# Local attention layers in 32-query blocks over 64 keys, one exponential for four heads, and Ln/Exp in place of pow

## The chip, the cores and the metric

The kernel runs on the 8 cores of one Trainium2 chip, each with its own batch half, without exchange between them. The metric is device microseconds of the slowest core. The engines of a core are PE (TensorE), DVE (VectorE), ACT (ScalarE), POOL (GpSimd) and SP, which issues the DMAs. They run side by side and wait for each other by semaphores.

## The reference, cut to what matters

Two blocks run one after the other. The change touches only the last part of the second, `_L1_ffn_ref`: six layers of local attention (16 heads of 64, window 32) and a GELU feed-forward layer.

```python
def local_attention(q, k, v):                    # w = WINDOW = 32, nw = n // 32
    bk2, bv2 = (look(bk), look(bv))              # a block's keys: the block before it and itself, 64
    mask = (it < jb) | (it > jb + w) | (jb == -1)
    sim = jnp.einsum('bhwie,bhwje->bhwij', bq, bk2) * QK_SCALE
    sim = jnp.where(mask, -jnp.finfo(sim.dtype).max, sim)
    attn = jax.nn.softmax(sim, -1)
    out = jnp.einsum('bhwij,bhwje->bhwie', attn, bv2)
...
q = l2norm(q) * qs                               # t / max(norm(t), 1e-12)
k = l2norm(k) * ksc
q = q * cos * scale + rotate_half(q) * sin * scale
k = k * cos * inv + rotate_half(k) * sin * inv
...
for i in range(DEPTH):                           # 6
    x = attn_layer(shift_tokens(x), Wqkv[i], q_scale[i], k_scale[i], Wo[i]) + x
    x = ffn_layer(shift_tokens(x), ln_g[i], ln_b[i], W1[i], b1[i], W2[i], b2[i]) + x
```

## The kernel before

All earlier stages are the same in both kernels. The last one, `windowed_layers` (line 264), works on 5 tiles of 128 tokens for 6 layers: 30 tiles. An item is a group of four heads of one tile (`NG` = 4 groups), so there are 120 items. Everything is fp32 but the masks.

The order is written out by hand: every engine runs the same loop `for i in rounds`, and in round i does one step for each of several items, the newest i, the others older by a fixed lag. Four rounds make a tile, and the feed-forward steps of a tile fall each in one of these four. Within a round each engine takes its steps in the order of its loop and waits for semaphores.

An item goes through these steps, with the lag in rounds. *Lag 0:* PE `project` (line 387) makes q and k of four heads in `psQK` (128 x 512) and v in `psV`; ACT `squares` (L540) and `evacuate_v` (L546); DVE `rotate` multiplies by the rotary tables into `tc` and `tsn` (L625, L629) and sums the squares into `ss` (L634); POOL `scale_qk` clamps `ss` (L745), adds `tc` and `tsn` for q (L749) and k (L751), takes the power -0.5 for `rn` (L756) and scales k (L759); q stays unscaled. *Lag 2 (ROT):* PE turns q and k (L412), ACT copies them to `qT` and `kT`. *Lag 3 (SCORE):* PE writes masks and scores to `psS` (L422, L428), in blocks of 64 queries over 96 keys; DVE takes the negated maximum (L639) and multiplies it by `rn` (L643, `nmax`); ACT takes four exponentials of 96 columns straight from `psS`, with `rn` as scale, `nmax` as bias and an accumulated sum (L562). *Lag 4 (SCALED):* DVE `invert` (L647), POOL `scale_p` (L739). *Lag 5 (TURN_P):* PE turns p (L439) into `psP`, DVE copies it (L661). *Lag 6 (WEIGH):* PE weighs v (L453), DVE copies the result (L654).

A tile's steps, with lags: Wo at 10 (Y, L464), the token shift at 11 (L473), statistics and normalisation at 12 (NORMED: DVE L674 to L683, POOL L772 and L774, PE L480), gate at 13 (L485), GELU at 14 on ACT (L580), up at 15 (L485, then DVE L694), the second product Y2 at 16 (L505, DVE L701). They share the bank `psF` (Y2 uses part of `psO`).

In a round ACT goes squares, GELU, v, features, q/k copies, exponentials. DVE goes invert, rotate with the sums of squares, Y2's add, `hT`, statistics, maxima, normalize, oT, prT, Wo's add, fnT. ScalarE's function tables are loaded where the function changes: before GELU (L580) and before the next exponential (L562).

## Time and profile before

| | us |
|---|---|
| median of 3 runs | 1682.3 (1679.2 to 1691.88) |
| profiled execution, its own time | 1684.4 |
| its span, slowest core (core 6) | 1682.6 |
| spans of the eight cores | 1658.8 to 1682.6 |
| PE / DVE / ACT / POOL busy, whole span | 1335.5 / 1147.8 / 840.5 / 720.8 |
| first and last start of an item's squares | 885.8, 1627.7 |

The page of the profile gives the span in forty slices of 42 us. The stage of the change fills the slices from the 22nd on; in them PE is busy eight or nine tenths, DVE seven or eight, ACT six or seven and POOL seven or eight. A busy PE there is a PE with something in its pipe, not one at its peak. Numbers with L are lines of the kernel before.

### The profile page before, as it was taken

What the parts mean: (1) busy time and instruction counts of PE and PEld (TensorE: products, weight loads), DVE (VectorE), ACT (ScalarE), POOL (GpSimd) and SP (SyncE); (2) the same over time, 40 slices, a digit from 0 to 9 for tenths busy, and PEclk for the clock granted to TensorE, in tenths of its full rate; (3) what the DMA queues carried; (4) which work ended last, traced back from release to release, by engine and by line L of the source; (5) the groups of instructions that cost most, each with busy time, mean ns of one, the idle gap of its engine ahead of it and who ended that gap; (6) DMA issues with size and microseconds to landing.
All of it is one profiled execution on the core that took longest, in us unless ns stands there. A gap on an engine that the chain in (4) does not pass through costs nothing. (4 is left out here: it accounts for less than half of the span.)

```text
span 1682.6 us, 35971 instructions; the slowest of 8 cores (1658.8 to 1682.6 us)
## 1 busy us (share of the span) xinstructions
PE 1335.5 (79%) x13281; PEld 899.1 (53%) x13281; DVE 1147.8 (68%) x2962; ACT 840.5 (50%) x2178; POOL 720.8 (43%) x963
## 2 busy tenths in 40 slices
PE   4369996568996813999948889889889889889886
PEld 3124443445664601566634666666666666666665
DVE  3458888577772472788816777777777777777773
ACT  1112121116664101677715667767767767667662
POOL 1213232011110120000018887778777877787771
PEclk9655555679997765799968999999999999999996
DMA  6130000000000004322131000100100100100000
GB/s 193 47 89 0 1 1 0 2 16 5 4 5 18 1 5 101 95 77 77 58 107 52 2 2 2 69 2 2 69 2 2 69 2 1 69 2 2 2 2 9
DMA packets 31005, 53.05 MB, mean 32 GB/s; under 512 B 8482, under 2 KB 23086, under 8 KB 29760
## 3 DMA queue, kind: packets, MB, share of 16 engines
q1 hardware_dynamic: 29872, 49.18, 9.5%
...
q8 instruction: 107, 1.75, 0.4%
...
## 5 line engine op out<-in xcount | busy, mean ns | idle before, releaser
L562 ACT ACTIVATE w_pr<-w_psS,w_nmax,w_rn 128x96 f32<-128x96 f32 x480 | 200.7, 427 | 183.2 <-DVE w_nmax L643 182.8
L756 POOL TENSOR_TENSOR w_rn<-w_ssm,w_half 128x8 f32<-128x8 f32 x120 | 207.8, 1731 | 0.0
L396 PE MATMUL w_psQK<-w_wqkv,w_xsT 128*128 128x512 f32 x240 | 135.8, 649 | 15.1 <-DMA w_scales<-scales_dram 11.3
L625 DVE TENSOR_TENSOR w_tc<-w_psQK,w_rot 128x256 f32<-128x256 f32 x240 | 100.6, 419 | 55.1 <-ACT w_sq L540 55.1
L402 PE MATMUL w_psV<-w_wqkv,w_xsT 128*96 128x256 f32 x480 | 137.0, 412 | 0.0
L1329 ACT ACTIVATE a_prT<-a_psE 128x512 f32<-128x512 f32 (+1 forms) x192 | 100.9, 578 | 61.0 <-PE a_psE L1172 59.7
L402 PEld LDWEIGHTS w_psV<-w_wqkv,w_xsT 128*96 128x96 f32 x480 | 85.3, 178 | 82.6 <-issue 67.0
L629 DVE TENSOR_TENSOR w_tsn<-w_psQK,w_rot 128x128 f32<-128x128 f32 x480 | 114.8, 281 | 0.0
L739 POOL TENSOR_TENSOR w_pr<-w_pr,w_rz 128x384 f32<-128x384 f32 x120 | 99.3, 827 | 18.0 <-DVE w_rz L647 18.0
L1600 DVE CUSTOM_DVE_ANT_0 c_z<-c_ps,c_bt 128x1024 f32<-128x1024 f32 x80 | 97.1, 1215 | 13.8 <-DMA c_bt<-bias 13.6
L731 POOL MEMSET w_kT<- 128x5376 f32 x1 | 4.6, 4578 | 235.4 <-POOLq L73 235.4
L1574 ACT ACTIVATE c_pr<-c_z,c_nmax 128x1024 f32<-128x1024 f32 x80 | 91.3, 1141 | 25.4 <-DVE c_nmax L1600 25.3
L453 PE MATMUL w_psO<-w_prT,w_v 96*64 96x64 f32 x1920 | 82.7, 228 | 18.6 <-DVE XNW L701 17.9
L562 ACT ACTIVATION_READ_ACCUMULATOR w_pr<-w_psS,w_nmax,w_rn 128x1 f32 x480 | 95.2, 198 | 0.0
L1517 PE MATMUL c_ps<-ident,c_pr 128*128 128x128 f32 x640 | 92.7, 291 | 0.0
L1517 PEld LDWEIGHTS c_ps<-ident,c_pr 128*128 128x128 f32 x640 | 72.9, 147 | 36.1 <-issue 32.8
L540 ACT ACTIVATE w_sq<-w_psQK 128x512 f32<-128x512 f32 x120 | 71.9, 599 | 38.1 <-PE w_psQK L396 37.8
L453 PEld LDWEIGHTS w_psO<-w_prT,w_v 96*64 96x64 f32 x1920 | 66.9, 138 | 41.8 <-issue 41.0
L647 DVE RECIPROCAL w_rz<-w_zs 128x4 f32<-128x4 f32 x120 | 21.0, 175 | 98.7 <-ACT w_pr L562 98.7
L751 POOL TENSOR_TENSOR w_kadd<-w_tc,w_tsn 128x256 f32<-128x256 f32 x120 | 87.1, 726 | 0.0
L749 POOL TENSOR_TENSOR w_qk<-w_tc,w_tsn 128x256 f32<-128x256 f32 x120 | 87.1, 726 | 0.0
L759 POOL TENSOR_TENSOR w_qk<-w_kadd,w_rn 128x256 f32<-128x256 f32 x120 | 73.7, 614 | 17.2
...
## 6 DMA issues: line engine op xcount, KB each, us to landing
...
qst<-a_rows SPq DMA_DIRECT2D x128, 2.2 KB
...
```

The costliest lines, as they stand in the source:

```text
L396: pe.matmul(psQK[:], xsT[:, WIN + t * P:WIN + (t + 1) * P], wqkv[:, b, u, 0:2 * GW], start=True, stop=True)\
L402: mm = pe.matmul(psV[0:KW, p * GW:(p + 1) * GW], xsT[:, at:at + KW], wqkv[:, b, u, 2 * GW:3 * GW], start=True, stop=True, skip_group_check ...
L453: mm = pe.matmul(psO[h % 2 * WD:(h % 2 + 1) * WD, h // 2 * P + p * HALF:h // 2 * P + (p + 1) * HALF], v[:, n % VR, p, h * WD:(h + 1) * WD] ...
L562: e = act.activation(pr[:, n % PRR, h, :], psS[:, h % 2, h // 2 * KW:(h // 2 + 1) * KW], ACT.Exp, bias=nmax[:, n % 2, h:h + 1], scale=rn[: ...
L625: dve.tensor_tensor(tc[:, n % 2, j], qkv[:, j], rot[:, b, t:t + 1, j, 0, :].broadcast_to([P, GH, WD]), ALU.mult)
L629: r = dve.tensor_tensor(tsn[:, n % 2, j, :, a], qkv[:, j, :, z], rot[:, b, t:t + 1, j, 1, a].broadcast_to([P, GH, 32]), ALU.mult)
L739: pool.tensor_tensor(part_, part_, rz[:, n % PRR].rearrange("p (h a) -> p h a", a=1).broadcast_to([P, GH, KW]), ALU.mult).then_inc(s["scal ...
L756: pool.tensor_tensor(rn[:, n % RNR], ssm[:, n % 2], half[:], ALU.pow).then_inc(s["rinv"], 1)
L1329: act.activation(prT[:, j % 2, u, 0:width], psE[n % BANKS][:, 0:width], ACT.Exp).then_inc(s["probs"], 1)
L1517: mm = pe.transpose(psT[k][:, j * P:(j + 1) * P], pr[:, n % RING, c:c + P], ident[:])
L1574: act.activation(pr[:, i % RING], z[:, i % 2], ACT.Exp, bias=nmax[:, i % 2:i % 2 + 1], scale=-1.0)\
L1600: dve.tensor_tensor_reduce(z[:, i % 2], psS(i), bt[:, h % 2, c:c + N], -1.0, 3.0e38, ALU.add, ALU.min, nmax[:, i % 2:i % 2 + 1]).then_inc( ...
```

## The change

Blocks are now 32 queries over 64 keys (`KW` = 64). A tile has four blocks; the 128 partitions of `psS` hold two head pairs by two blocks, and its columns the other two halves, so an item's scores are 256 columns wide instead of 384. There are 16 score products of 32 x 64 and 16 weighing products of 64 x 32 where there were eight and eight. q and k are copied in one step to `qkT`, v has 128 rows.

q is now scaled as k is. The norms of two items are handled together: POOL clamps (L768), ACT takes Ln and Exp with scale -0.5 (L558, L560), POOL refines that guess with four small operations (L785 to L791) and scales q and k in one operation of 512 columns (L804); q and k are added in one operation (L776).

DVE takes the negated maximum (L654) and adds it to the scores into SBUF (`below`, L658). One exponential of 256 columns (L572) follows, in the next round; DVE sums it (L666). p is turned into free columns of `psS` (L444). Both function tables are now loaded by hand, gelu's before GELU and the one with Ln and Exp right behind it. The lags grow by one. The last power, in the normalisation (L820), stays.

```diff
-    ROT, SCORE, SCALED, TURN_P, WEIGH = 2, 3, 4, 5, 6
-    FEATURES, Y, SHIFT, NORMED, GATE, GELU, UP, Y2 = -3, 10, 11, 12, 13, 14, 15, 16
+    ROT, SCORE, SCALED, TURN_P, WEIGH = 3, 4, 5, 6, 7
+    FEATURES, Y, SHIFT, NORMED, GATE, GELU, UP, Y2 = -2, 11, 12, 13, 14, 15, 16, 17
...
-                for a, p, c in np.ndindex(2, 2, 2):
-                    r = slice(c * WD, (c + 1) * WD)
-                    at = t * P + p * HALF
-                    mm = pe.matmul(psS[p * HALF:(p + 1) * HALF, c, a * KW:(a + 1) * KW],
-                                   qT[r, n % 2, a, p * HALF:(p + 1) * HALF], kT[r, u, a, at:at + KW],
+                for far, a, odd, c in np.ndindex(2, 2, 2, 2):
+                    r, g, at = slice(c * WD, (c + 1) * WD), 2 * a + odd, t * P + (2 * far + odd) * WIN
+                    mm = pe.matmul(psS[g * WIN:(g + 1) * WIN, c, far * KW:(far + 1) * KW],
+                                   qkT[r, u, a, WIN + at:2 * WIN + at], qkT[r, u, 2 + a, at:at + KW],
                                    start=False, stop=True, skip_group_check=True)
...
             def turn_p(n):
                 pe.wait_ge(s["scaled"], n + 1)
-                if n:
-                    pe.wait_ge(s["prT_sb"], n)
-                for h in range(GH):
-                    mm = pe.transpose(psP[0:KW, h * P:(h + 1) * P], pr[:, n % PRR, h, :], ident[:])
+                pe.wait_ge(s["shifted_s"], min(n + 2, items))
+                for c in range(2):
+                    mm = pe.transpose(psS[:, c, PT], pr[:, n % 2, c], ident[:])
...
+                if is_item(i - TURN_P):
+                    turn_p(i - TURN_P)
                 if is_item(i - ROT):
                     turn_qk(i - ROT)
...
-                if is_item(i - TURN_P):
-                    turn_p(i - TURN_P)
                 if is_item(i - WEIGH):
                     weigh(i - WEIGH)
+                if is_item(i):
+                    values(i)
...
+            def guess_norms(k):
+                act.wait_ge(s["clamped"], k + 1)
+                act.activation(logs[:, k % 2], ssm[:, k % 2], ACT.Ln).then_inc(s["logs"], 1)
+                act.wait_ge(s["logs"], k + 1)
+                act.activation(guess[:, k % 2], logs[:, k % 2], ACT.Exp, scale=-0.5).then_inc(s["guess"], 1)
...
             def exponentials(n):
-                for h in range(GH):
-                    e = act.activation(pr[:, n % PRR, h, :], psS[:, h % 2, h // 2 * KW:(h // 2 + 1) * KW], ACT.Exp,
-                                       bias=nmax[:, n % 2, h:h + 1], scale=rn[:, n % RNR, h:h + 1], accum_out=zs[:, n % PRR, h:h + 1])
-                e.then_inc(s["probs"], 1)
+                act.wait_ge(s["shifted_s"], n + 1)
+                if n >= 2:
+                    act.wait_ge(s["prT_ps"], n - 1)
+                act.activation(pr[:, n % 2], below[:, n % 2], ACT.Exp).then_inc(s["probs"], 1)
...
+                act.preload_act_table_set("gelu_and_others")
                 for c, (f0, fw) in enumerate(FC):
                     g = act.activation(gl[0:fw, c, :], pgate[0:fw, c * P:(c + 1) * P], ACT.Gelu,
                                        bias=b1[0:fw, T // WT % 2, 1, c:c + 1])
                 g.then_inc(s["gelu"], 1)
+                act.preload_act_table_set("natural_log_exp_and_others")
...
             for i in rounds:
+                if is_item(i - SCALED):
+                    exponentials(i - SCALED)
+                if is_pair(i - 2):
+                    guess_norms((i - 2) // 2)
                 if is_item(i):
                     squares(i)
```

POOL, from the normalisation's `w_rstd` on (a row names the tile that is written and those that are read). Before, to the end of what round i has and the next `w_pr`:

```order
L774 TENSOR_TENSOR w_rstd<-w_vr,w_half 128x1
L745 TENSOR_SCALAR w_ssm<-w_ss 128x8
L749 TENSOR_TENSOR w_qk<-w_tc,w_tsn 128x256
L751 TENSOR_TENSOR w_kadd<-w_tc,w_tsn 128x256
L756 TENSOR_TENSOR w_rn<-w_ssm,w_half 128x8
L759 TENSOR_TENSOR w_qk<-w_kadd,w_rn 128x256
L739 TENSOR_TENSOR w_pr<-w_pr,w_rz 128x384
```

and now:

```order
L820 TENSOR_TENSOR w_rstd<-w_vr,w_half 128x1
L776 TENSOR_TENSOR w_turned<-w_tc,w_tsn 128x512
L796 TENSOR_TENSOR w_pr<-w_pr,w_rz 128x256
L768 TENSOR_SCALAR w_ssm<-w_ss 128x16
L785 TENSOR_TENSOR w_gg<-w_guess 128x16
L787 TENSOR_TENSOR w_xgg<-w_gg,w_ssm 128x16
L789 TENSOR_SCALAR w_corr<-w_xgg 128x16
L791 TENSOR_TENSOR w_rn<-w_corr,w_guess 128x16
L804 TENSOR_TENSOR w_qk<-w_turned,w_rn 128x512
L776 TENSOR_TENSOR w_turned<-w_tc,w_tsn 128x512
```

The clamp `w_ssm` now stands behind the add of the round and `scale_p`, and the small operations on `w_guess` wait for ACT between them.

DVE in a round with the `w_hT` of a tile. Before, from the rotation on (`w_x` is Wo's add of the round before):

```order
L647 RECIPROCAL w_rz<-w_zs 128x4
L625 TENSOR_TENSOR w_tc<-w_psQK,w_rot 128x256
L629 TENSOR_TENSOR w_tsn<-w_psQK,w_rot 128x4x32 x2
L625 TENSOR_TENSOR w_tc<-w_psQK,w_rot 128x256
L629 TENSOR_TENSOR w_tsn<-w_psQK,w_rot 128x4x32 x2
L634 TENSOR_REDUCE w_ss<-w_sq 128x8
L694 SCALAR_TENSOR_TENSOR w_hT<-w_psF,w_b,w_gl 128x128 x2
```

and now:

```order
L687 COPY w_prT<-w_psS 128x256
L637 TENSOR_TENSOR w_tc<-w_psQK,w_rot 128x512
L640 TENSOR_TENSOR w_tsn<-w_psQK,w_rot 128x8x32 x2
L666 TENSOR_REDUCE w_zs<-w_pr 128x4
L654 TENSOR_REDUCE w_nmax<-w_psS 128x4
L658 TENSOR_TENSOR w_below<-w_psS,w_nmax 128x256
L673 RECIPROCAL w_rz<-w_zs 128x4
L719 SCALAR_TENSOR_TENSOR w_hT<-w_psF,w_b,w_gl 128x128 x2
```

The copy of prT moved from the round's end to its start, and `w_hT` from ahead of the maximum to behind it.

## Rows read from the trace of the kernel before

**Rows 1.** one tile, w_sq: the squares of an item, first and last start
```profile
L540 ACT ACTIVATE w_sq<-w_psQK x120: 597/599/604, 885.8 to 1627.7; 128x512 f32<-128x512 f32 x120
```

**Rows 2.** waits of the layers, 900 to 1620 us: total us, times, longest
```profile
ACT w_pr L562 <- DVE w_nmax L643: 177.8, 89, 2.8
...
DVE w_tc L625 <- ACT w_sq L540: 48.6, 109, 1.6
...
PE w_psF L473 <- DVE w_hT L694: 20.4, 26, 0.8
```

**Rows 3.** timeline of DVE, end of the maxima in five rounds: start us, us
```profile
1200.28 0.45 DVE L643 TENSOR_TENSOR w_nmax<-w_rawmax,w_rn 128x4 f32<-128x4 f32 x1
...
1206.35 0.16 DVE L643 TENSOR_TENSOR w_nmax<-w_rawmax,w_rn 128x4 f32<-128x4 f32 x1
...
1212.03 0.64 DVE L643 TENSOR_TENSOR w_nmax<-w_rawmax,w_rn 128x4 f32<-128x4 f32 x1
...
1217.62 0.55 DVE L643 TENSOR_TENSOR w_nmax<-w_rawmax,w_rn 128x4 f32<-128x4 f32 x1
...
1225.18 0.45 DVE L643 TENSOR_TENSOR w_nmax<-w_rawmax,w_rn 128x4 f32<-128x4 f32 x1
```

**Rows 4.** timeline of ACT and DVE in one round: start us, us
```profile
1212.70 0.43 ACT L562 ACTIVATE w_pr<-w_psS,w_nmax,w_rn 128x96 f32<-128x96 f32 x1 [1.29 <-DVE w_nmax L643]
...
1214.36 0.60 ACT L540 ACTIVATE w_sq<-w_psQK 128x512 f32<-128x512 f32 x1
...
1214.99 0.42 DVE L625 TENSOR_TENSOR w_tc<-w_psQK,w_rot 128x256 f32<-128x256 f32 x1 [0.31 <-ACT w_sq L540]
...
1216.45 0.68 DVE L634 TENSOR_REDUCE w_ss<-w_sq 128x8 f32<-128x512 f32 x1
...
1217.04 0.55 DVE L639 TENSOR_REDUCE w_rawmax<-w_psS 128x4 f32<-128x384 f32 x1
...
1218.18 1.28 ACT L562 ACT_TABLE_LOAD   x1
```

**Rows 5.** timeline of PE in the same round: start us, us
```profile
1212.68 1.02 PE L396 MATMUL w_psQK<-w_wqkv,w_xsT 128*128 128x512 f32 x2
...
1214.84 0.33 PE L422 MATMUL w_psS<-w_masks,w_identb 128*128 128x192 bf16 x2
...
1215.10 0.56 PE L428 MATMUL w_psS<-w_kT,w_qT 64*64 64x96 f32 x16
...
1215.59 0.64 PE L439 MATMUL w_psP<-ident,w_pr 128*96 128x128 f32 x4
...
1216.16 0.69 PE L453 MATMUL w_psO<-w_prT,w_v 96*64 96x64 f32 x16
...
1217.29 2.02 PE L464 MATMUL w_psF<-w_wo,w_oT 128*128 128x128 f32 x16 [0.44 <-ACT w_gl L580]
```

**Rows 6.** timeline of the normalisation's hand-over, 1205 to 1208 us
```profile
1205.98 0.23 POOL L772 TENSOR_SCALAR w_vr<-w_mv 128x1 f32<-128x1 f32 x1 [1.69 <-DVE w_mv L678]
...
1206.91 0.32 DVE L683 TENSOR_SCALAR w_fn<-w_x,w_mv,w_rstd 128x64 f32<-128x64 f32 x1 [0.41 <-POOL w_rstd L774]
```

**Rows 7.** groups by line and shape, POOL and DVE: busy us, mean ns of one
```profile
L756 POOL TENSOR_TENSOR w_rn<-w_ssm,w_half 128x8 f32<-128x8 f32 x120 | 207.8, 1731 | 0.0
...
L749 POOL TENSOR_TENSOR w_qk<-w_tc,w_tsn 128x256 f32<-128x256 f32 x120 | 87.1, 726 | 0.0
...
L759 POOL TENSOR_TENSOR w_qk<-w_kadd,w_rn 128x256 f32<-128x256 f32 x120 | 73.7, 614 | 17.2
...
L251 POOL TENSOR_TENSOR XW<-XW,pick_late 128x640 f32<-128x640 f32 x1 | 1.5, 1530 | 4.5 <-ACTq L229 4.5
...
L967 DVE TENSOR_TENSOR Cp_kvtok<-Cp_psV,Cp_bkv 128x512 f32<-128x512 f32 x2 | 1.4, 688 | 0.2 <-PE Cp_psV L911 0.2
...
L694 DVE SCALAR_TENSOR_TENSOR w_hT<-w_psF,w_b,w_gl 128x128 f32<-128x128 f32 x60 | 18.0, 342 | 6.5 <-PE w_psF L485 6.5
```

**Rows 8.** a stretch: us, PE, PEld, DVE, ACT, POOL busy (x), PEclk, DMA, GB/s
```profile
1233.05:1236.46 3.41, 3.41 (x11) 2.22 (x10) 3.41 (x11) 1.35 (x4) 3.41 (x2) 0.50 0.00 0
```

More of the change, by code:

```diff
@@ L49 @@
 HALF = P // 2
-KW = HALF + WIN
+KW = 2 * WIN
 FI = int(D * 4 * 2 / 3)
@@ L344, in is_item, with is_pair @@
             return 0 <= n < items
+        def is_pair(n):
+            return n % 2 == 0 and is_item(n)
         def is_tile(n):
@@ L397, in project, with values @@
                     .then_inc(s["qk_full"], 1)
+            def values(n):
+                T, u, t, b = place(n)
                 if n:
                     pe.wait_ge(s["v_sb"], n)
-                for p in range(2):
-                    at = t * P + p * HALF
-                    mm = pe.matmul(psV[0:KW, p * GW:(p + 1) * GW], xsT[:, at:at + KW], wqkv[:, b, u, 2 * GW:3 * GW],
+                for back in range(2):
+                    at = t * P + (1 - back) * WIN
+                    mm = pe.matmul(psV[:, back * GW:(back + 1) * GW], xsT[:, at:at + P], wqkv[:, b, u, 2 * GW:3 * GW],
                                    start=True, stop=True, skip_group_check=True)
@@ L631, in rotate @@
-                r.then_inc(s["rotated"], 1)
-                if n >= 2:
-                    dve.wait_ge(s["clamped"], n - 1)
-                dve.tensor_reduce(ss[:, n % 2], sq[:, n % 2], AX.X, ALU.add).then_inc(s["norms"], 1)
+                table = rot[:, b, t].rearrange("p (j a) k d -> p j a k d", a=1)
+                dve.tensor_tensor(tc[:, n % 2], qkv, table[:, :, :, 0, :].broadcast_to([P, 2, GH, WD]), ALU.mult)
+                for hh in range(2):
+                    a, z = slice(hh * 32, hh * 32 + 32), slice(32 - hh * 32, 64 - hh * 32)
+                    r = dve.tensor_tensor(tsn[:, n % 2, :, :, a], qkv[:, :, :, z],
+                                          table[:, :, :, 1, a].broadcast_to([P, 2, GH, 32]), ALU.mult)
@@ L642, in maxima @@
                 dve.wait_ge(s["maxes"], n + 1)
-                dve.tensor_tensor(nmax[:, n % 2], rawmax[:, n % 2], rn[:, n % RNR, 0:GH], ALU.mult).then_inc(s["nmaxes"], 1)
+                if n >= 2:
+                    dve.wait_ge(s["probs"], n - 1)
+                dve.tensor_tensor(below[:, n % 2].rearrange("p c (f k) -> p c f k", f=2), by_key,
+                                  nmax[:, n % 2].rearrange("p c (f a) -> p c f a", a=1).broadcast_to([P, 2, 2, KW]), ALU.add)\
+                    .then_inc(s["shifted_s"], 1)
@@ L773, in deviation @@
                 pool.wait_ge(s["f_var"], T + 1)
-                pool.tensor_tensor(rstd[:], vr[:], half[:, 0:1], ALU.pow).then_inc(s["f_rstd"], 1)
+                pool.tensor_tensor(rstd[:], vr[:], half[:], ALU.pow).then_inc(s["f_rstd"], 1)
             for i in rounds:
-                if is_item(i - SCALED):
-                    scale_p(i - SCALED)
+                if is_pair(i - 2):
+                    refine_norms((i - 2) // 2)
+                if is_item(i - 2):
+                    scale_qk(i - 2)
                 if is_tile(i - NORMED):
@@ L781, in _ @@
                 if is_item(i):
-                    scale_qk(i)
+                    add_turned(i)
+                if is_item(i - SCALED):
+                    scale_p(i - SCALED)
+                if is_pair(i - 1):
+                    clamp((i - 1) // 2)
                 if is_tile(i - SHIFT):
@@ L2105, in constants @@
     c["rot"] = rot.reshape(TB, P, 2, 2 * WD).transpose(1, 0, 2, 3)[:, half * HALO:half * HALO + WT].astype(np.float32)
-    back = np.arange(P)[:, None] % HALF - (np.arange(KW)[None, :] - WIN)
-    m = np.where((back >= 0) & (back <= WIN), 0.0, NEG)
+    back = np.arange(P)[:, None] % WIN - (np.arange(KW)[None, :] - WIN)
+    m = np.tile(np.where((back >= 0) & (back <= WIN), 0.0, NEG), 2)
     first = m.copy()
-    first[:HALF, :WIN] = NEG
-    c["wmask"] = np.stack([np.tile(first, 2), np.tile(m, 2)], 1).astype(bf16)
+    first[np.arange(P) // WIN % 2 == 0, :WIN] = NEG
+    c["wmask"] = np.stack([first, m], 1).astype(bf16)
     c["shift"] = np.eye(P, k=1, dtype=np.float32)
```

178 lines of the change are left out of this document (96 added, 82 removed).

## The prediction

> **What bounds the kernel now.** I read the tile of squares first, to get the pitch of the layers: 120 items start between 885.8 and 1627.7 us [rows 1], 741.9 / 119 = 6.23 us an item. Only these layers change, so all that follows is about this pitch. A round is one pass of the written order, here from the end of one `nmax` to the next. Five of them end at 1200.73, 1206.51, 1212.67, 1218.17 and 1225.63 [rows 3]: 5.78 (Y2 and normalisation), 6.16 (features, gate), 5.50 (Wo, GELU) and 7.46 us (shift, up), 24.9 us a tile. No engine is full over these; they are set by a loop through two engines. The waits name it: ACT's exponentials wait 177.8 us for `nmax`, DVE's rotation 48.6 us for the squares [rows 2]. One round shows it whole [rows 4]: exponentials 12.70 to 14.36 (1.66), squares to the first product at 14.99 (0.63), rotation to 16.45 (1.46), sums of squares 0.59, maximum 0.58, `nmax` 0.55 and 0.03 to the next exponential: 5.50. The next round pays 1.28 more, because the exp table is loaded back only when `nmax` is there. DVE's tile work ahead of the maximum (`hT`, three of 0.34 that overlap a little [rows 7], 0.8; Y2 and statistics 0.7) is in the loop too. Adding these up gives 5.8, 6.1, 5.5 and 7.5, 24.9 a tile, as seen. So I trust this way of adding and use it on the new order.
>
> PE is not the bound but near it. In the same round [rows 5] QK, V and turning q and k take 2.16 (QK and V 0.86 each), masks 0.26, scores 0.49, turning p 0.57 (0.49 without its wait), weighing 0.60: 4.0 an item. Wo's sixteen instructions take 1.8; gate, up and Y2 have six of the same 0.11, 2.0; with shift, features and normed 4.4 a tile, or 1.1 an item. Of 6.23, 5.1 is work.
>
> **The change, part by part.** *Exponentials off the loop.* Four exps of 96 columns with accumulator reads (1.66) become one of 256, which the squares' 0.60 for 512 and 0.43 for 96 put near 0.4 to 0.5. It reads SBUF and belongs to a maximum of the round before. The squares no longer queue behind this round's maximum: that loop is cut. The reload (1.28) moves behind GELU, where only q, k and v copies stand behind it.
>
> *DVE.* Prices are start to start, 0.08 less than a duration, as rows 4 show for 0.68 against 0.59. Rotation: one product of 512 (0.688 by a PSUM sum of 512 [rows 7], so 0.60) and two of 256 (0.42, so 0.34 each): 1.28 for 1.46. Maximum over 256 and the subtraction of 256, which waits for it: 0.42 + 0.03 + 0.42 = 0.87 for 1.13. New: sums of p over 256, 0.34. The copy of prT falls from 0.60 to 0.34. Squares' sums stay. The DVE loses only about 0.3 an item.
>
> *POOL.* Out go pow (1.73) and two adds of 0.73 [rows 7]. In come one add of 512 (0.726 for 256 and 1.530 for 640 give 1.26), one product of 512 (0.614 plus 256 columns at about 1.7 ns, 1.05), scale_p of 256 (0.61) and per pair a clamp and four small operations, each 0.23 and a hand-over [rows 6], 1.3 together. 3.6 an item: not a bound, but it holds a serial stretch (below).
>
> *PE.* V as before (the streamed columns are the same). Turning p: two for four, -0.25. Masks 128 wide, -0.12. Scores and weighing double from 16 to 32 instructions each. Rows 5 bound them: 16 score instructions of 96 columns take 0.56 with their pipe, though QK streams 512 columns in about 0.43, which makes 96 columns 0.08 and sixteen in a line 1.3. So the four 64 by 64 corners run together. The new scores have eight blocks of 32 output rows, 64 columns (0.054): 32 / 8 x 0.054 = 0.22 and 0.17 of changing shape, 0.39. The new weighing has four blocks instead of two, 32 columns; as its loaded weights stay 64 columns wide I give it no gain, 0.60 (0.38 if it has one). The other end is that each instruction keeps its price, 0.49 / 16 and 0.57 / 16: 0.98 and 1.15. I take the low end, since the rows show corners side by side. PE then has 3.5 an item, 4.6 with the tile's part.
> [...]
>
> *The new rounds, by hand,* from the end of one subtraction (D) to the next. Without tile work, an even round: D, squares' sums done 0.78, clamp to 1.1, Ln and Exp to 1.6, squares to 2.2, rotation 1.28, sums 0.34, maximum 0.87: 4.7. An odd one has no clamp but waits for POOL's add, scale_p, then turn p and its copy (1.9), then the same: 4.4. Mean 4.55 against 5.50.
> With tile work, one tile:
> Features/gate round, 7.5: D, Y2's add and statistics 0.9, POOL's rstd by 1.9 (rows 6: 1.0 from its inputs to `fn`), then, queued behind it on POOL, the add of 512 to 3.1, scale_p to 3.7, clamp to 3.95; Ln, Exp 4.4; squares 4.95; rotation, sums, maximum 7.5. Before, this place cost 6.16.
> Wo/GELU round, 4.35: POOL is still at refine, product, add and scale_p until 1.05; turn p and copy to 1.85; 2.5 of DVE.
> Shift/up round, 6.3: PE carries it: weigh 0.6, V 0.86, Wo 1.8, QK 0.86, up 0.66, turn p 0.4, copy, then 2.5 of DVE. Both GELU loads end before.
> Y2/normalisation round, 5.9: D, `hT` 0.9 and now behind the maximum, so that the shift waits for it longer than its 0.78 of today [rows 2]; shift, QK 1.1, y2 and turn p 1.1, copy 0.4, 2.5 of DVE.
> Sum 24.05. [...] The longest new round doesn't go through PE, so I add 0.15: 24.2 a tile.
>
> **The sum.** Twelve rounds before the first tile work at 5.5 are 66, so today's other 107 rounds (26.75 tiles) take 741.9 - 66 = 676, 25.3 a tile. After: 12 x 4.55 + 26.75 x 24.2 = 54.6 + 647.4 = 702.0, 39.9 less. The emptying has one round more and shorter ones: 0. The profiled execution took 1684.4 us (span 1682.6), 2.1 above the median shown: 1684.4 - 40 = **1644 us**. A change of under 1% (17 us) can't be told from none in this kernel.
>
> **The rivals.** *A (forecast, 0.55):* the loop is cut, new serial stretches give half back; own range 1618 to 1665. Prices as above; if weighing gains from its four blocks too, 0.2 a round where PE carries it, and hand-overs are a little shorter, 23.3 a tile, 1620.
> *B, PE takes over, slower (0.20):* scores and weighing keep the price per instruction, 1.15 more an item. In the shift/up round all of it is in the way, in the Wo round most: 2.1 a tile; without tile work PE (4.7) passes DVE, 0.2 a round. 26.75 x 26.3 + 12 x 4.75 = 760.5, 18.6 more than now: 1703. It turns into a loss once the 64 instructions take 1.9 us, 29 ns each. For it: no row shows eight blocks side by side. Against: the four that rows 5 show.
> *C, the gain is given back on the way clamp, Ln, Exp, squares (0.17):* if these small steps take 1.5 us instead of 0.75, 0.75 a tile and 0.4 a round before it: 20 + 5, 1669. With slower POOL operations of 512 as well, up to 1690. For it: three engines hand over within a round, and rows 6 show 0.3 a step. Against: only even rounds have it.
> *D, rounds overlap more than I walked (0.08):* then the fullest engine counts, DVE 3.8 an item and 2.9 a tile, 18.0, with waits some 21: 24.2 - 21 = 3.2 x 26.75 = 86 less, 1558. Against: today's rounds show no such slack, and the walk above fits them.
>
> **How the numbers follow.** Faster by over 1% means 1665 or less: A and D and a corner of C, 0.64. Slower by over 1% is most of B and the end of C, 0.17. The rest, 0.19, is C and B's lower end. The range, 1612 to 1703, takes in A, C and B up to its own sum; outside lie D and the far end of B, some 0.16.
>
> **What would show it.** The pitch of the squares should be 5.9. The longest round should be the one with features and gate, DVE's first product waiting there for the squares and these for Ln on ACT, with POOL's clamp behind its add of 512. 32 score instructions should start within about 0.25 us, 32 of weighing within 0.45; if they take 0.9 and more, B is right and PE's idle time vanishes. The wait of exponentials for the maximum should be near nothing. The shift's wait for `hT` should be over 1 us. The prediction falls if the engines' hand-overs cost twice what rows 6 show, or if PE's share of the Wo round is over 6.5 us.

## The result, and the profile after

| | before | after |
|---|---|---|
| median, us | 1682.8 (1679.2 to 1691.88, 5 runs) | 1737.5 (1734.5 to 1801.6, 5 runs) |
| ratio of the times | | 1.032, 95% interval 1.029 to 1.035 |
| profiled execution, span of the slowest core | 1682.6 (core 6) | 1735.4 (core 7) |

The changed kernel is 3.2% slower. A median, here and below, is over all executions, while a ratio leaves out those in which the cores of one die ran at a lower clock, such as two of the five after (1794.9 and 1801.6 us). The forecast was 1644 us with a range to 1703: the sign is wrong, and the time lies outside the range. Numbers with L are from here on lines of the changed kernel; in rows of the runs below they are lines of that run's kernel, which can differ by some ten.

The line of the squares gives the pitch of an item, as [rows 1] did:

```profile
L545 ACT ACTIVATE w_sq<-w_psQK x120: 578/597/602, 883.4 to 1664.8; 128x512 f32<-128x512 f32 x120
```

(1664.8 - 883.4) / 119 = 6.57 us an item, where the kernel before takes 6.23 and 5.9 was forecast. 781.4 us instead of 702.0 makes 79.4 of the miss of 92.8 in the span (1735.4 against 1682.6 - 40 = 1642.6). The rest is the emptying, 70.6 us from the last squares to the end and 54.9 before, 15.7 more where I had put 0, less the 2.4 us by which the squares begin earlier.

The waits of the layers, 900 to 1660 us (total us, times, longest), stand against [rows 2]:

```profile
ACT w_v L551 <- PE w_psV L408: 226.7, 88, 5.4
DVE w_prT L687 <- PE w_psS L444: 173.3, 112, 3.8
POOL w_vr L818 <- DVE w_mv L703: 135.1, 27, 5.3
...
ACT w_sq L545 <- PE w_psQK L398: 94.0, 80, 1.8
...
PE w_psO L457 <- DVE XNW L726: 51.9, 26, 2.1
...
PE w_psF L476 <- DVE w_hT L719: 23.3, 26, 0.9
...
ACT w_logs L558 <- POOL w_ssm L768: 13.3, 17, 2.8
```

The exponentials' wait for the maximum (177.8 us) is gone: that loop is cut, as forecast. ACT and DVE now wait for PE above all, POOL for DVE's statistics, and PE itself waits 51.9 us for Y2's sum (`XNW`, 2 us in every tile). The kernel before has for this:

```profile
PE w_psO L453 <- DVE XNW L701: 17.9, 26, 1.1
```

The clamp's way to Ln, my rival C, holds ACT 13.3 us in all. The shift's wait for the hidden product is 0.9 us a tile (23.3 / 26), hardly more than before and not over 1.

The rounds show where it went. These are four subtractions of one tile, each the end of a round:

```profile
1181.39 0.42 DVE L658 TENSOR_TENSOR w_below<-w_psS,w_nmax 128x256 f32<-128x256 f32 x1
...
1187.92 0.42 DVE L658 TENSOR_TENSOR w_below<-w_psS,w_nmax 128x256 f32<-128x256 f32 x1
...
1196.73 0.42 DVE L658 TENSOR_TENSOR w_below<-w_psS,w_nmax 128x256 f32<-128x256 f32 x1
...
1202.28 0.42 DVE L658 TENSOR_TENSOR w_below<-w_psS,w_nmax 128x256 f32<-128x256 f32 x1
```

6.53 us (Y2 and normalisation), 8.81 (features, gate), 5.55 (Wo, GELU), and 6.43 for shift/up behind them: 27.3 a tile, where 25.4 was seen before and 24.2 forecast. The same stretches in the table by windows (us, busy time and number of PE, PEld, DVE, ACT, POOL, then the granted clock):

```profile
1182.20:1188.35 6.15, 3.80 (x52) 2.75 (x52) 4.14 (x13) 1.83 (x4) 1.83 (x3) 1.00 0.00 0
1188.35:1197.16 8.81, 7.78 (x113) 5.33 (x114) 6.34 (x19) 3.07 (x8) 5.84 (x11) 0.61 0.01 3
1197.16:1202.70 5.54, 5.37 (x89) 4.05 (x89) 3.83 (x11) 3.95 (x8) 2.81 (x4) 1.00 0.01 3
...
970.00:1590.00 620.00, 527.07 (x7966) 391.52 (x7966) 432.94 (x1167) 295.39 (x616) 340.51 (x570) 0.88 0.07 20
```

PE works 3.80 of 6.15 us in the Y2 round; in the next one the granted clock is 0.61 on the mean: 0.50 in 6.83 of its 8.81 us. Such stretches of 6.83 us begin at 1162.48, 1189.79 and 1217.10, 27.3 us apart; one of them:

```profile
1189.79:1196.62 6.83, 6.20 (x68) 3.83 (x70) 4.54 (x10) 3.07 (x8) 4.80 (x10) 0.50 0.01 4
```

Over the layers the mean is 0.88. The same window of the kernel before has 0.97:

```profile
970.00:1590.00 620.00, 543.26 (x5619) 405.23 (x5620) 471.51 (x1449) 427.49 (x1340) 490.00 (x659) 0.97 0.06 20
```

The features/gate round of the changed kernel, PE, DVE, POOL and ACT by the timeline:

```profile
1188.35 0.26 DVE L726 TENSOR_TENSOR XNW<-w_psO,w_x1b 128x128 f32<-128x128 f32 x1
...
1188.76 0.67 PE L457 MATMUL w_psO<-w_prT,w_v 64*64 64x32 f32 x32 [1.98 <-DVE XNW L726]
...
1189.35 1.68 PE L408 MATMUL w_psV<-w_wqkv,w_xsT 128*128 128x256 f32 x4
...
1190.05 1.26 POOL L776 TENSOR_TENSOR w_turned<-w_tc,w_tsn 128x512 f32<-128x512 f32 x1
1190.11 1.24 DVE L708 TENSOR_SCALAR w_fn<-w_x,w_mv,w_rstd 128x64 f32<-128x64 f32 x1 [0.44 <-POOL w_rstd L820]
...
1191.93 1.92 PE L398 MATMUL w_psQK<-w_wqkv,w_xsT 128*128 128x512 f32 x2
1191.96 0.27 POOL L768 TENSOR_SCALAR w_ssm<-w_ss 128x16 f32<-128x16 f32 x1
...
1192.51 0.21 ACT L560 ACTIVATE w_guess<-w_logs 128x16 f32<-128x16 f32 x1
...
1193.89 0.60 ACT L545 ACTIVATE w_sq<-w_psQK 128x512 f32<-128x512 f32 x1 [1.16 <-PE w_psQK L398]
```

Three things are seen. The weighing stood 1.98 us for Y2's sum, with V, the turning of the normalised rows and QK behind it. The first half of those rows (`w_fn`) took 1.24 us, 0.32 before [rows 6], and ended as POOL's add ended. QK took 1.92 us at the clock of 0.50, where it takes 1.02 at 1.00 (from 1198.54), and the squares came 1.17 us after Ln and Exp were done: they waited for PE, not for these. Ln and Exp themselves ended 4.4 us after the subtraction (1188.34 to 1192.72), as the prediction had walked it. A second line of work, on PE, ended later.

### The profile page after: what moved, and what is told of

It reads as the page before. It is cut to its first block and busy times, and to the rows that moved or that the text cites. A ratio compares the mean times of both kernels' runs of the same rounds, so it can differ in the third digit from the quotient of the medians.

```text
span 1735.4 us, 42566 instructions; the slowest of 8 cores (1718.8 to 1735.4 us)
## 1 busy us (share of the span) xinstructions
PE 1355.1 (78%) x16881; PEld 914.9 (53%) x16881; DVE 1137.4 (66%) x2722; ACT 705.7 (41%) x1341; POOL 563.3 (32%) x903
## 5 line engine op out<-in xcount | busy, mean ns | idle before, releaser
L776 POOL TENSOR_TENSOR w_turned<-w_tc,w_tsn 128x512 f32<-128x512 f32 x120 | 151.8, 1265 | 134.6 <-DVE w_tsn L640 134.2
L408 PE MATMUL w_psV<-w_wqkv,w_xsT 128*128 128x256 f32 x480 | 157.9, 458 | 0.0
L457 PE MATMUL w_psO<-w_prT,w_v 64*64 64x32 f32 x3840 | 90.8, 236 | 55.8 <-DVE XNW L726 54.1
L804 POOL TENSOR_TENSOR w_qk<-w_turned,w_rn 128x512 f32<-128x512 f32 x120 | 125.2, 1043 | 8.2 <-issue 0.4
L457 PEld LDWEIGHTS w_psO<-w_prT,w_v 64*64 64x64 f32 x3840 | 77.6, 151 | 69.8 <-issue 61.8
L408 PEld LDWEIGHTS w_psV<-w_wqkv,w_xsT 128*128 128x128 f32 x480 | 92.9, 214 | 16.4 <-issue 1.8
L1626 ACT ACTIVATE c_pr<-c_z,c_nmax 128x1024 f32<-128x1024 f32 x80 | 91.2, 1140 | 24.6 <-DVE c_nmax L1652 24.5
L640 DVE TENSOR_TENSOR w_tsn<-w_psQK,w_rot 128x256 f32<-128x256 f32 x240 | 89.5, 415 | 0.0
L637 DVE TENSOR_TENSOR w_tc<-w_psQK,w_rot 128x512 f32<-128x512 f32 x120 | 82.2, 685 | 9.8 <-ACT w_sq L545 9.8
L418 PE MATMUL w_psT<-ident,w_qk 128*128 128x128 f32 x480 | 80.9, 296 | 0.0
L1427 DVE TENSOR_REDUCE a_nmax<-a_psS 128x1 f32<-128x384 f32 (+1 forms) x128 | 63.8, 519 | 25.8 <-PE a_psS L1224 24.2
L648 DVE TENSOR_REDUCE w_ss<-w_sq 128x8 f32<-128x512 f32 x120 | 78.7, 656 | 0.0
```

The source lines that it names most:

```text
L408: mm = pe.matmul(psV[:, back * GW:(back + 1) * GW], xsT[:, at:at + P], wqkv[:, b, u, 2 * GW:3 * GW], start=True, stop=True, skip_group_che ...
L418: mm = pe.transpose(psT[:, j * P:(j + 1) * P], qk[:, n % 2, j * P:(j + 1) * P], ident[:])
L457: mm = pe.matmul(psO[c * WD:(c + 1) * WD, far, q:q + WIN], v[keys, n % VR, 1 - odd, h * WD:(h + 1) * WD], prT[keys, n % 2, c, q:q + WIN], ...
L637: dve.tensor_tensor(tc[:, n % 2], qkv, table[:, :, :, 0, :].broadcast_to([P, 2, GH, WD]), ALU.mult)
L640: r = dve.tensor_tensor(tsn[:, n % 2, :, :, a], qkv[:, :, :, z], table[:, :, :, 1, a].broadcast_to([P, 2, GH, 32]), ALU.mult)
L776: pool.tensor_tensor(turned[:, n % 3], tc[:, n % 2].rearrange(flat), tsn[:, n % 2].rearrange(flat), ALU.add)\
```

## The experiments

Theory CHAIN: PE's written order is the bound, and waits in it count in full. Theory CLOCK: the lower clock behind these holes is what costs. Theory LOCK: DVE's first half of the normalised rows is held by POOL's add. The table gives, for each kernel, the median lengths of rounds that ran wholly at clock 1.00, over all cores, and what that makes a tile; the mean tile as it ran, on the core named; and the mean clock of that core from 970 to 1590 us. The kernel before was timed again beside each group of runs, with medians from 1679.1 to 1681.7 us, and the ratios are to those.

| kernel | shift/up | Y2, norm. | features, gate | Wo, GELU | tile at 1.00 | mean tile | clock | us |
|---|---|---|---|---|---|---|---|---|
| before (core 6) | 7.45 | 5.78 | 6.15 | 5.50 | 24.9 | 25.4 | 0.97 | 1682.8 |
| after (7) | 6.43 | 6.53 | none | 5.57 | - | 27.3 | 0.88 | 1737.5 |
| busy_pe (7) | 6.43 | 6.69 | 9.57 | 4.66 | 27.4 | 27.7 | 1.00 | 1749.4 |
| busy_small (4) | 6.43 | 6.53 | 7.71 | 4.67 | 25.3 | 25.5 | 0.99 | 1682.0 |
| pool_order (7) | 6.43 | 6.53 | 6.74 | 4.75 | 24.5 | 25.7 | 0.93 | 1691.2 |
| pool_order_busy (5) | 6.43 | 6.53 | 6.81 | 4.67 | 24.4 | 24.7 | 0.99 | 1659.7 |
| y2_only (1) | 6.43 | 7.19 | 6.13 | 4.67 | 24.4 | 24.9 | 0.98 | 1672.0 |
| dve_order (7) | 7.20 | 5.76 | 6.13 | 4.67 | 23.8 | 24.4 | 0.98 | 1647.5 |
| both_orders (1) | 7.20 | 5.76 | 6.72 | 4.74 | 24.4 | 25.1 | 0.97 | 1680.6 |
| add_first (4) | 7.20 | 5.76 | 5.79 | 4.67 | 23.4 | 24.2 | 0.98 | 1643.0 |
| add_first_busy (2) | 7.20 | 5.76 | 5.79 | 4.67 | 23.4 | 23.8 | 0.99 | 1633.7 |
| old_late_sum (0) | 6.77 | 6.27 | 7.49 | 5.50 | 26.0 | 28.0 | 0.92 | 1750.8 |

**The clock: busy_pe, busy_small.** Idle matmuls that nobody reads, the fillers, in PE's holes. The edit is that of busy_pe, with 7 ahead of the weighing that waits for Y2's sum, 3 ahead of the shift and 5 ahead of the turning of the normalised rows; busy_small has 4, 1 and 0.

```diff
+            def keep_busy(i, count):
+                pe.wait_ge(s["qkT_sb"], min(i - ROT + 1, items))
+                for _ in range(count):
+                    pe.matmul(psT[:, 0:2 * P], ident[:], rot0[:, 0].rearrange("p j d -> p (j d)"),
+                              start=True, stop=True, skip_group_check=True)
...
+                if is_tile(i - Y2):
+                    keep_busy(i, 7)
                 if is_item(i - WEIGH):
                     weigh(i - WEIGH)
...
                 if is_tile(i - SHIFT):
+                    keep_busy(i, 3)
                     shift_tokens((i - SHIFT) // NG)
                 if is_tile(i - NORMED):
+                    keep_busy(i, 5)
                     turn_normed((i - NORMED) // NG)
```

> [...] Theory CLOCK (the granted clock of 0.50 over 6.8 of every 27.3 us is what lifts a tile from about 25.2 to 27.3): the clock stays high, features/gate falls from 8.8 to about 7.6, Wo/GELU from 5.6 to 4.7, a tile to 25.2 and the time by 50 us, to about 1687. Theory CHAIN (the time is lost in waits between the engines, the clock only follows): the clock may rise, but the tile stays above 26.8 and the time within 12 us of 1737; it rises by some us where the fillers are longer than the holes.

Measured: 1749.4 us, ratio 1.042 (1.040 to 1.045). The clock is 1.00, Wo/GELU fell to 4.66, but the features/gate round went up to 9.6. Its timeline says why:

```profile
1186.27 0.33 DVE L718 TENSOR_SCALAR w_fn<-w_psF,w_mv,w_rstd 128x64 f32<-128x64 f32 x1
...
1186.47 2.32 PE L514 MATMUL w_psT<-w_rot,ident 128*128 128x256 f32 x10
...
1188.63 0.27 PE L483 MATMUL w_psF<-ident,w_fn 128*128 128x128 f32 x1
```

The fillers are L514 here. Five of them are ten entries and take 2.32 us, 0.46 each, twice the 0.22 that I had counted: that is one entry of 256 columns, half of the 0.43 for the 512 of QK (two entries from 1212.68 to V's start at 1213.54 in the kernel before). The rows were there at 1186.60 and were turned at 1188.63, 2.0 us late. So this run alone decides nothing between the theories.

> The changed kernel with fillers sized to the holes. In busy_pe one filler took 0.46 us, not 0.22, and the five before the turning of the normalised rows ended 2.0 us after these rows were there. Here four stand before the weighing (1.85 of a hole of 1.98), one before the shift (0.46 of 0.9), none before the turning. Theory CLOCK as one half of the loss: the clock stays at 1.00 nearly all the time, the features/gate round is 7.6 instead of 8.8 and Wo/GELU 4.7 instead of 5.6, a tile 25.2: 25.2 x 26.75 against 27.3 is 56 us, near 1683, with all waits for Y2's sum still there. If the clock is only a sign of the waits and costs nothing: 1730 or more, with the clock high. If one filler too few leaves the clock low in every tile: near 1737 and undecided.

Measured: 1682.0 us, ratio 1.002 (0.999 to 1.006), the 1683 that CLOCK gives. The window of the layers on core 4:

```profile
970.00:1590.00 620.00, 560.58 (x8781) 421.03 (x8781) 462.36 (x1248) 316.27 (x657) 364.80 (x609) 0.99 0.06 21
```

The features/gate round took 7.7 instead of 8.8, Wo/GELU 4.7 instead of 5.6. In the profiled execution (1704.2 us) cores 6 and 7 had a clock of 0.93 in this window and 26.2 us a tile, the other six 0.99 to 1.00 and 25.4 to 25.6. Work that computes nothing takes 55 us off (50 by the two ratios). It brings the changed kernel level with the kernel before, no further: the lower clock is the larger part of the 79 us that the pitch misses against the forecast, not the whole. The Wo/GELU round was 5.6 in the changed kernel though it ran at 1.00, since PE came late out of the round before: V (L408) began 0.25 us ahead of that round's end (1196.91 against 1197.15), 1.12 in dve_order (1162.28 against 1163.40).

The same place of the features/gate round at clock 1.00, where the subtraction had ended at 1186.60:

```profile
1190.77 0.22 ACT L570 ACTIVATE w_guess<-w_logs 128x16 f32<-128x16 f32 x1
...
1191.21 0.60 ACT L555 ACTIVATE w_sq<-w_psQK 128x512 f32<-128x512 f32 x1 [0.22 <-PE w_psQK L398]
```

Exp is done after 4.4 us as in the changed kernel, and the squares now begin 0.22 us behind it instead of 1.17. So at the full clock the two lines, PE's and that over clamp, Ln and Exp, end almost together.

**The order on DVE: dve_order, y2_only.**

```diff
                 if is_item(i - SCALED):
                     sums(i - SCALED)
+                if is_tile(i - Y2):
+                    add_y2((i - Y2) // NG)
+                if is_tile(i - UP):
+                    hidden((i - UP) // NG)
+                if is_tile(i - NORMED):
+                    moments((i - NORMED) // NG)
                 if is_item(i - SCORE):
                     maxima(i - SCORE)
                 if is_item(i - SCALED):
                     invert(i - SCALED)
-                if is_tile(i - Y2):
-                    add_y2((i - Y2) // NG)
-                if is_tile(i - UP):
-                    hidden((i - UP) // NG)
-                if is_tile(i - NORMED):
-                    moments((i - NORMED) // NG)
```

> The changed kernel with Y2's sum, the hidden product and the statistics ahead of maximum and subtraction on DVE, where the kernel before has them; nothing else. Theory CHAIN: PE's weighing waits 2.0 us a tile for Y2's sum and the shift 0.9 for the hidden product because both stand behind the maximum; the maximum is late by 0.8 in two rounds, but the next QK isn't bound by it, so a tile loses 1.5 to 1.8 us, about 45 us in all, near 1692, and the two waits fall under 0.3 us. Theory CLOCK: the tile stays locked at 27.3 (as long as PE has holes of this size), 1730 to 1740. A third view, that DVE's order only moves the wait to the maximum: no change, and DVE's copy of p waits as much less as PE waits more.

Measured: 1647.5 us, ratio 0.981 (0.979 to 0.983): 90 us less than the changed kernel, twice what CHAIN gave. The same place as above:

```profile
1155.74 0.28 DVE L726 TENSOR_TENSOR XNW<-w_psO,w_x1b 128x128 f32<-128x128 f32 x1
...
1156.16 0.67 PE L457 MATMUL w_psO<-w_prT,w_v 64*64 64x32 f32 x32 [1.13 <-DVE XNW L726]
...
1157.85 0.92 DVE L708 TENSOR_SCALAR w_fn<-w_x,w_mv,w_rstd 128x64 f32<-128x64 f32 x1
```

The hole before the weighing shrank from 1.98 to 1.13 us (not under 0.3, as expected), and with it most of the low clock went: 0.98 from 970 to 1590 us on this core, 0.98 to 1.00 on the others. CLOCK's view that the tile would stay at 27.3 us was wrong. At clock 1.00 the reordering is worth 25.3 - 23.8 = 1.5 us a tile, about 41 us, near the 45 that CHAIN had; the other half of the 90 is the clock, which I had not added to it. That the mean tile, 24.3 over all cores, is nearly the forecast's 24.2 is chance: the rounds are 7.2, 5.8, 6.1 and 4.7, not my 6.3, 5.9, 7.5 and 4.35.

y2_only is the same without the hidden product's move.

> The changed kernel with Y2's sum and the statistics ahead of the maximum, the hidden product left behind it. Splits dve_order's 90 us. If the wait of the weighing for Y2's sum (54 us in the layers) is what counts: features/gate falls to about 6.1 as in dve_order, shift/up stays at 6.4 and Y2/normalisation at about 7.3, and the time is 1650 to 1665. If the shift's wait for the hidden product counts as much: above 1690.

Measured: 1672.0 us, ratio 0.995 (0.993 to 0.997). Between the two: Y2's sum and the statistics bring 66 us of the 90, less than expected (1650 to 1665 us); the round of features is 6.13 and that of Y2 7.19, as said. The shift still waits for the hidden product, 0.9 us a tile, and QK behind it.

**The order on POOL: pool_order, both_orders, add_first.**

```diff
-                if is_tile(i - NORMED):
-                    deviation((i - NORMED) // NG)
                 if is_item(i):
                     add_turned(i)
                 if is_item(i - SCALED):
                     scale_p(i - SCALED)
+                if is_tile(i - NORMED):
+                    deviation((i - NORMED) // NG)
```

> The changed kernel with POOL's add of the turned halves and the scaling of p ahead of the normalisation's two small operations; nothing else. POOL stands idle 5.2 us ahead of these in the trace, so the add costs nothing there. Theory LOCK (the first half of the normalised rows takes 1.24 us on DVE instead of 0.32, because POOL's add of 512 columns runs beside it): it falls to 0.32 to 0.35, the turning of the normalised rows and QK come 0.9 earlier, and the features/gate round goes from 8.8 to about 7.9: 20 to 24 us, to about 1715. If the length of that round is set by clamp, Ln and Exp as predicted, the gain is 1.3 a tile, 35 us. If by the clock alone, within 8 us of 1737.

Measured: 1691.2 us, ratio 1.006 (1.005 to 1.008), 46 less than the changed kernel. The line of the rows' first half (count, shortest/median/longest ns), first of the changed kernel, then of pool_order:

```profile
L708 DVE TENSOR_SCALAR w_fn<-w_x,w_mv,w_rstd x30: 315/1245/1247, 943.5 to 1720.2; 128x64 f32<-128x64 f32 x30
```

```profile
L708 DVE TENSOR_SCALAR w_fn<-w_x,w_mv,w_rstd x30: 314/315/315, 942.4 to 1675.3; 128x64 f32<-128x64 f32 x30
```

LOCK holds for the instruction: 1.24 us became 0.315, with no other edit to it. Its half that reads `psF` takes 0.33 to 0.34 in both. The round of features and gate is 6.7 at clock 1.00 instead of 7.7; that is 26 us, and the other 20 are the clock again, 0.93 instead of 0.88. How much of the 26 is LOCK's is not shown. The edit also takes POOL's add and the scaling of p out of the clamp's way: Exp ends 3.4 us after the subtraction in pool_order_busy, 4.4 in busy_small. With the rows' half alone made shorter, at clock 1.00 the squares could have come only 0.22 us earlier before they waited for Exp.

> pool_order with the fillers of busy_small. pool_order has rounds of 6.43, 6.53, 6.74 and 4.67 us where the clock is 1.00, 24.4 a tile, but 25.6 on the mean with 0.12 of the time at 0.50. If the clock explains the rest: the clock stays up, a tile takes 24.4 to 24.5, 1.15 x 26.75 = 31 us less than 1691, near 1660. If the fillers' own cost or another wait takes it back: above 1675.

Measured: 1659.7 us, ratio 0.987 (0.985 to 0.989), on the number. So the gains of the clock and of the order on POOL add up: the mean tile is then 24.7 us, near the 24.4 of its rounds at clock 1.00.

both_orders is dve_order with pool_order's edit.

> dve_order and pool_order together. In dve_order the first half of the normalised rows still takes 0.92 us beside POOL's add (0.31 in pool_order) and PE waits 1.2 a tile for them. If the two effects add: the features/gate round goes from 6.13 to about 5.5, a tile from 24.2 to about 23.5, 15 to 18 us below dve_order's 1647, near 1630. If DVE's maximum is the next bound there, the round stays within 0.2 of 6.13 and the time within 6 us of 1647.

Measured: 1680.6 us, ratio 1.001 (0.998 to 1.004), 33 more than dve_order: neither expectation. The features/gate round is 6.72 at clock 1.00, against 6.13. POOL and DVE there:

```profile
1167.17 0.21 DVE L703 BATCH_NORM_AGGREGATE w_mv<-w_stats 128x2 f32<-128x12 f32 x1
...
1168.04 0.17 DVE L673 RECIPROCAL w_rz<-w_zs 128x4 f32<-128x4 f32 x1
...
1168.29 0.61 POOL L796 TENSOR_TENSOR w_pr<-w_pr,w_rz 128x256 f32<-128x256 f32 x1 [0.59 <-DVE w_rz L673]
...
1168.98 0.22 POOL L818 TENSOR_SCALAR w_vr<-w_mv 128x1 f32<-128x1 f32 x1
...
1169.89 0.31 DVE L708 TENSOR_SCALAR w_fn<-w_x,w_mv,w_rstd 128x64 f32<-128x64 f32 x1 [1.11 <-POOL w_rstd L820]
```

With the statistics early, the scaling of p in front of them on POOL is in the way: it waits for the reciprocal behind the subtraction. The lock is gone, but the two small operations begin 1.6 us after the statistics are there (1168.98 against 1167.38). The longer round is 0.59 x 26.75 = 16 us of the 33; the rest was not taken apart, and the clock is again a little lower (0.97 against 0.98). Two edits that each gain give, together, less than one of them.

add_first puts the two small operations between the add and the scaling of p.

> dve_order with POOL's add of the turned halves ahead of the normalisation's two small operations, and the scaling of p behind them. In both_orders the scaling of p stood ahead too; it waited for the reciprocal behind DVE's subtraction and held these two up by 1.3 us after their input was there (1167.37 to 1168.98), so that the features/gate round took 6.72 against 6.13 in dve_order. Here they start within 0.4 us of their input. Theory QUEUE (the order on POOL decides when the normalised rows come): they are there about 0.45 us earlier than in dve_order, that round falls to 5.7, a tile to about 23.7, and the time to 1630 to 1640. If the scaling of p, now beside the first half of the rows, slows it on DVE as the add did: 6.1 and about 1647. If the round is not bound there: 1647 as well.

Measured: 1643.0 us, ratio 0.979 (0.974 to 0.983). The round is 5.79 at clock 1.00, 0.34 less than in dve_order, near the 5.7 of QUEUE; on the mean of the tiles too, about 9 us. The measured 4.5 us to dve_order lie within the interval. The rows' first half now runs beside the scaling of p and ends 0.05 us behind it:

```profile
1254.62 0.61 POOL L796 TENSOR_TENSOR w_pr<-w_pr,w_rz 128x256 f32<-128x256 f32 x1
1254.70 0.58 DVE L708 TENSOR_SCALAR w_fn<-w_x,w_mv,w_rstd 128x64 f32<-128x64 f32 x1
```

**Both causes mended: add_first_busy,** add_first with `keep_busy(i, 2)` ahead of the weighing.

> add_first with two fillers a tile (0.92 us) in the 1.13 us hole before the weighing. add_first still has the clock at 0.50 for 0.042 of the layers' time; rounds wholly at 1.00 add up to 23.4 a tile, its mean is 23.9. If the fillers hold the clock and cost nothing: 0.45 x 26.75 = 12 us less than 1643, near 1631, the fastest of all. If two fillers aren't enough to hold it, or delay the weighing: 1640 to 1650.

Measured: 1633.7 us, ratio 0.969 (0.963 to 0.975), near the 1631 expected: 3% under the kernel before and 6% under the changed one. It is the lowest median of all, though its interval overlaps that of add_first a little.

**Single parts of the change in the kernel before, and one undone.** early_reload loads both tables by hand in the kernel before:

```diff
+            act.preload_act_table_set("natural_log_exp_and_others")
             act.wait_ge(s["rel"], 3 * 16)
...
+                act.preload_act_table_set("gelu_and_others")
                 for c, (f0, fw) in enumerate(FC):
                     g = act.activation(gl[0:fw, c, :], ...
                 g.then_inc(s["gelu"], 1)
+                act.preload_act_table_set("natural_log_exp_and_others")
```

> The kernel before with one part of the change alone: both function tables loaded by hand, the one with Exp right behind GELU instead of at the next exponential. The prediction took 1.28 us a tile as moved out of the loop: the shift/up round goes from 7.45 to 6.2, 26.75 x 1.28 = 34 us less, about 1648. The other theory (the new order of the change would have lost this anyway, since the round hangs on PE's Wo): the round falls by less than 0.4, under 10 us.

Measured: 1683.2 us, ratio 1.001 (1.000 to 1.003): nothing, so the expected 34 us are not there. ACT behind GELU:

```profile
1213.45 0.87 ACT L582 ACTIVATE w_gl<-w_psF,w_b 128x128 f32<-128x128 f32 x3
1214.34 1.28 ACT L585 ACT_TABLE_LOAD   x1
...
1215.63 0.59 ACT L547 ACTIVATE w_v<-w_psV 96x512 f32<-96x512 f32 x1
1216.13 0.37 ACT L554 ACTIVATE w_qT<-w_psT 128x256 f32<-128x256 f32 x1
1216.39 0.38 ACT L555 ACTIVATE w_kT<-w_psT 128x256 f32<-128x256 f32 x1
1216.65 0.43 ACT L563 ACTIVATE w_pr<-w_psS,w_nmax,w_rn 128x96 f32<-128x96 f32 x1
```

ACT has no hole between GELU and the exponentials; 1.28 us put ahead of three copies delays the exponentials as much as behind them. In the kernel before, the load of [rows 4] began as `nmax` ended and looked like a wait for it; it was ACT's own line of work that was full. The other view had the number (under 10 us) but gave PE's Wo as the reason, which these rows do not show.

old_late_sum has the change's DVE order in the kernel before, and nothing else:

```diff
+                if is_item(i - SCORE):
+                    maxima(i - SCORE)
                 if is_tile(i - Y2):
                     add_y2((i - Y2) // NG)
                 if is_tile(i - UP):
                     hidden((i - UP) // NG)
                 if is_tile(i - NORMED):
                     moments((i - NORMED) // NG)
-                if is_item(i - SCORE):
-                    maxima(i - SCORE)
```

> The kernel before with one part of the change alone: Y2's sum, the hidden product and the statistics behind the maximum on DVE. Theory PLACE (this order is a loss only where PE's weighing, V and QK stand behind it in one line, as in the changed kernel, where PE bounds the rounds): here ACT's exponentials bound the rounds and get the maximum 0.8 us earlier twice a tile; the gain and the later sum about cancel, within 15 us of 1680. Theory ORDER (it is a loss in any kernel of this kind): the weighing's wait for the sum grows by 1.1 us and shows in full, 1705 or more.

Measured: 1750.8 us, ratio 1.041 (1.038 to 1.044): PLACE is wrong, and ORDER has the time but not the way to it. This one edit costs the old kernel 70 us. Rounds at clock 1.00 are 6.77 (shift/up), 7.49 (features, gate) and 5.50; that of Y2 is 7.9 on the mean and 6.27 in the few rounds that ran at 1.00, where 5.78 was. The four sum to 26.0 us against 24.9, 1.1 us or some 30 us in all; the mean tile is 28.0 against 25.4, so more than half of the loss comes with the clock. The waits of the layers, and the window from 970 to 1590 us:

```profile
ACT w_sq L540 <- PE w_psQK L396: 94.2, 53, 2.8
...
PE w_psF L473 <- DVE w_hT L694: 48.7, 26, 1.9
...
PE w_psO L453 <- DVE XNW L701: 16.1, 26, 1.0
```

```profile
970.00:1590.00 620.00, 524.48 (x5105) 388.07 (x5104) 434.03 (x1315) 392.48 (x1212) 444.24 (x597) 0.92 0.06 20
```

The weighing's wait for Y2's sum did not grow (16.1 us, 17.9 before), which ORDER had as its reason. The shift waits 48.7 us for the hidden product instead of 20.4 [rows 2], with QK behind it, for which the squares wait 94.2 us (20.6 in the kernel before), and the clock falls to 0.92.

pow_norms undoes Ln/Exp in both_orders: one power of 16 columns for two items.

```diff
-                g = guess[:, k % 2]
-                pool.tensor_tensor(gg[:], g, g, ALU.mult).then_inc(s["gg"], 1)
...
-                pool.tensor_tensor(rn[:, k % 2], corr[:], g, ALU.mult).then_inc(s["rinv"], 1)
+                pool.tensor_tensor(rn[:, k % 2], ssm[:, k % 2], halves[:], ALU.pow).then_inc(s["rinv"], 1)
...
-                if is_pair(i - 2):
-                    guess_norms((i - 2) // 2)
```

> both_orders with one part of the change undone: the norms of q and k by one power of 16 columns on POOL for two items, no Ln, no Exp, no small operations. The power took 1.73 us for 8 columns in the kernel before; for 16 it is 1.7 to 3.5. POOL has 1.3 to 5 us of idle time a round. If Ln/Exp brings nothing by itself here: within 8 us of both_orders, perhaps less, as squares no longer stand behind Ln and Exp on ACT. If 16 columns cost twice 8 (3.5 us) and scale_qk and scale_p of the round stand behind it: every second round is 1 to 2 us longer, 40 to 90 us more than both_orders.

Measured: 1684.8 us, ratio 1.002 (1.000 to 1.005), beside 1.001 (0.998 to 1.004) with Ln/Exp: no difference that can be told. The power of 16 columns takes 2.93 us on POOL, once for two items, and the time shows that POOL has room for it. In this order of steps, Ln/Exp in place of the power brings nothing by itself; in the others it was not tried.

## Why the prediction was wrong

What held. The rounds without tile work are 4.61 and 4.51 us, 4.55 forecast. The old loop was gone. The doubled instructions ran side by side: the scores start to weighing 0.38 us (0.39 forecast), weighing to V 0.60 (0.60), in these rows:

```profile
1179.79 0.46 PE L434 MATMUL w_psS<-w_qkT 64*32 64x64 f32 x32
...
1180.17 0.67 PE L457 MATMUL w_psO<-w_prT,w_v 64*64 64x32 f32 x32
...
1180.77 1.13 PE L408 MATMUL w_psV<-w_wqkv,w_xsT 128*128 128x256 f32 x4
```

So rival B, the only one beyond 1700, fell with its mechanism, though the time lies beyond its 1703. The 32 score entries in 0.38 us are 12 ns each, shape changes included, and scores and weighing together take 0.98 us, where B needed 1.9 for a loss. I had counted entries as matmuls: by the kernel's loops an fp32 matmul is two entries here, so these are 16 matmuls, 24 ns each on the mean. Rival C was priced too high: 13.3 us of wait, and clamp, Ln and Exp took 0.76 us in the features/gate rows (1191.96 to 1192.72), where the forecast had 0.75 and C 1.5.

What failed. Points 1, 4 and 5 are the terms by which the sum missed. Points 2 and 3 say what the walk did not see behind two of its steps; what they cost is already inside the rounds of 1 and 4, and is not added again.

1. *"The longest new round doesn't go through PE, so I add 0.15"* for the clock. It goes through PE: weighing, V, the turned rows and QK stood there in one line behind Y2's sum, and the squares waited for QK, not for Ln. At clock 1.00 this line ends only 0.22 us after the one that I had walked (busy_small), so 7.71 us stand against my 7.5. At the lower clock it ends 1.17 us after it, and the round takes 8.81. The clock fell at just this place, to 0.50 from 1189.79 on, 1.0 us after the hole of 1.98 us in PE's line; with fillers in the hole its mean was 0.99 (busy_small, core 4) instead of 0.88. No run shows the 0.15; busy_small showed in its place 55 us, about 2 us a tile. I had the row of the low clock, 3.41 us at 0.50 [rows 8], and read it as a fixed tax, when its amount changed with the holes on PE, and the change moved the holes.
2. *"Y2's add and statistics 0.9"* in the same round, and *"the shift waits for it longer"* in the one before. I saw the moved order and priced it as DVE's own time, 0.9 and 0.9, without asking what is queued on PE behind the two waits. Moving these steps back ahead of the maximum gives 1.5 us a tile at clock 1.00, 41 us (dve_order, against busy_small); with the clock 90. Of the shift's wait I had expected over 1 us; it was 0.9. In the kernel before, this edit alone costs 70 us (old_late_sum), more than the whole change.
3. `w_fn` *("rows 6: 1.0 from its inputs to `fn`")* taken with POOL idle beside it. The walk had put POOL's add of 512 right there, and didn't ask what the two do to each other: 0.93 us more on DVE. What that alone costs a tile is not shown; at clock 1.00 the line over Exp would take over after 0.22 us.
4. Rounds walked too short: at clock 1.00 Y2's is 6.53 against 5.9 (the four shift instructions take 0.7 together, where I had 0.25), Wo/GELU's 4.67 against 4.35, shift/up's 6.43 against 6.3, features/gate's 7.71 against 7.5. That is 1.3 us a tile, 35 us.
5. *"The emptying has one round more and shorter ones: 0"*: 15.7 us more. From the last subtraction on it is 44.1 against 38.0 us, with the clock at 0.58 and 0.65, and in busy_small 39.9 us with 0.84; the rest I put down to the added lag, which was not tested.

From the forecast's -40 us, with 1.3 and 1.85 us more a tile (84 us) and the 15.7 of the emptying, one comes to +60; +53 was seen. The 84 are 79.4 by the pitch, as the mean tile is 27.2 us and not 27.3, and the squares began 2.4 us earlier. What stays open is how the holes share in the low clock. That before the shift is left in y2_only, where the clock is 0.98, so it does little; those before the weighing and before the turning of the rows were not changed apart with the clock as the only thing to follow.
